# Second-layer expert weights on chip, chosen by a register on TensorE; first-layer weights in one smaller load, rounded for three products from block 11

**Trace summary.** One profiled execution on the slowest core, in us unless ns is written; L12 is line 12 of the kernel. 1 busy time (PEld: TensorE's weight loads), 2 busy tenths in 40 slices (PEclk: granted clock), 3 DMA queues, 4 the chain that ended last, 5 costly groups with the idle time before them and its releaser, 6 DMA issues.

```text
span 481.2 us, 8129 instructions
## 1 busy us (share of the span) xinstructions
PE 438.7 (91%) x2608; PEld 344.8 (72%) x2608; DVE 302.7 (63%) x899; ACT 268.4 (56%) x530; POOL 162.8 (34%) x164
## 2 busy tenths in 40 slices
PE   3999999999999999999999989887998899999930
PEld 2777667677677677677777755886987899999830
DVE  3555857967967967869869986444622132237784
ACT  2764565666566657656656643663443454545581
POOL 2102002043044044034124230645755545545540
PEclk9999999999999999999999999989999999999985
DMA  8920000000000000000000008756875878699543
GB/s 221 326 70 1 2 1 0 1 22 13 12 24 17 8 24 22 2 22 23 10 16 22 19 29 249 232 155 185 249 229 171 242 220 263 209 314 320 146 135 110
DMA packets 34442, 52.19 MB, mean 108 GB/s; under 512 B 4943, under 2 KB 24788, under 8 KB 34272
## 3 DMA queue, kind: packets, MB, share of 16 engines
q1 hardware_dynamic: 25136, 40.72, 28.4%
q0 software_dynamic: 4544, 8.54, 5.0%
q10 hardware_dynamic: 4720, 2.42, 1.7%
HBM read 39.82 MB, written 12.75 MB: 109 GB/s over the span
## 4 chain that ended last, share of the span: by engine, by line
PE 79%; DVE 7%; issue 3%; another core or an unknown queue 3%; DMA 3%; ACT 1%; POOL 1%; ACTq 1%; POOLq 0%; DVEq 0%; SPq 0%
PE psO L532 12%; PE psA L640 10%; PE psG L649 7%; PE psA L434 6%; PE psA L436 6%; PE psA L435 6%; PE psA L511 5%; PE psS L649 4%; PE psA L579 3%; PE psG L434 3%; PE psG L523 3%; PE psG L554 3%; PE psG L435 3%; PE psG L436 3%
## 5 line engine op out<-in xcount | busy, mean ns | idle before, releaser
L390 POOL DMA_INDIRECT expert_rows<-rows,pos x64 | 62.7, 980 | 115.2 <-DVE pos L1023 93.2
L415 POOL DMA_INDIRECT expert_results<-q_act,kT x56 | 55.3, 988 | 45.4 <-DVE q_act L1140 29.8
L532 PE MATMUL psO<-qn,mixed 128*128 128x512 f32 x128 | 65.5, 598 | 0.0
L668 ACT ACTIVATE kT<-psA,bf_col 128x512 f32<-128x512 f32 x64 | 43.9, 687 | 37.4 <-PE psA L436 32.2
L668 ACT ACTIVATE q_act<-psA,bf_col 128x512 f32<-128x512 f32 x64 | 44.0, 689 | 26.3 <-PE psA L436 21.0
L1054 DVE TENSOR_TENSOR qn<-q_act,psG 128x512 f32<-128x512 f32 x64 | 42.9, 682 | 5.3 <-PE psG L523 5.3
L819 DVE TENSOR_TENSOR k_lo<-psA,k_hi 128x512 fp32r<-128x512 f32 x64 | 43.7, 686 | 2.6 <-ACT k_hi L668 2.0
L511 PEld LDWEIGHTS psA<-cst,kT 128*128 128x128 f32 x256 | 31.0, 141 | 15.1 <-ACT kT L668 7.3
L640 PE MATMUL psA<-r_rest,xT_raw 128*128 128x256 f32 x168 | 40.7, 386 | 0.6 <-ACT r_rest L668 0.6
L434 PE MATMUL psA<-xT_hi,wk_hi 128*128 128x512 f32 x64 | 41.2, 644 | 0.0
L511 PE MATMUL psA<-cst,kT 128*128 128x128 f32 x256 | 38.6, 273 | 1.8 <-DVE k_lo L819 1.4
(11 more groups left out here) (180 smaller groups left out, 920.3 us busy)
## 6 DMA issues: line engine op xcount, KB each, us to landing
xT_raw<-w SPq DMA_DIRECT2D x21, 578.0 KB
x_raw<-w SPq DMA_DIRECT2D x18, 578.0 KB
kT<-expert_rows SPq DMA_DIRECT2D x28, 132.0 KB
x<-expert_results SPq DMA_DIRECT2D x4, 512.0 KB
xT_raw<-xT SPq DMA_DIRECT2D x1, 1792.0 KB, 11.0
q_act<-wqkvT SPq DMA_DIRECT2D x3, 512.0 KB, 7.7
rn<-expert_rows SPq DMA_DIRECT2D x11, 132.0 KB
expert_rows<-zeros SPq DMA_DIRECT2D x9, 132.0 KB, 16.1
```

The source lines that it names most:

```text
L390: pool.indirect_dma_start(xs, bass.IndirectOffsetOnAxis(ap=pos_2[o % 2][:, j, k:k + 1], axis=0), rows_2[o % 2][:, j, k, :], None).then_inc ...
L415: pool.indirect_dma_start(ys, bass.IndirectOffsetOnAxis(ap=xrow[r][:, c, D:D + 1].bitcast(I32), axis=0), yrow[u][:, c, :], None, bounds_ch ...
L532: mm(psO[:, :], mixed[:, c, :], qn[:, c % 4, :], start=c == 0, stop=c == CH - 1).then_inc(o_pe, 1)
L668: return act.activation(out_, in_, func, **kw)
```

**Timings so far.**

- time, median of three: 485.14 us (484.4 to 485.52)
- profiled execution: 483.02 us, span 481.2 us
- TensorE matmul busy: 438.7 us (91%)
- VectorE busy: 302.7 us (63%)
- ScalarE busy: 268.4 us (56%)
- GpSimd busy: 162.8 us (34%)
- DMA, mean over the span: 108 GB/s, 52.19 MB
- share of TensorE in the chain that ended last: 79%

**Reference program.**

```python
q, k = relu(q @ W_f + b_f), relu(k @ W_f + b_f)
kv = einsum('bhnd,bhne->bhde', k, v)
out = einsum('bhnd,bhde->bhne', q, kv) / (einsum('bhnd,bhd->bhn', q, k.sum(2))[..., None] + 1e-6)
x = layernorm(x + out.transpose(0, 2, 1, 3).reshape(B, N, H * D) @ W_out + b_out)
p, idx = top_k(softmax(x @ gate_w.T), 2)
h = gelu(x @ w1[idx] + b1[idx])              # 128 -> 512 of each chosen expert
y = h @ w2[idx] + b2[idx]                    # 512 -> 128
x = layernorm(x + sum(y * p))
```

**Patch.** The second-layer weights of all eight experts (2 MB) are loaded once, into the space of x after its last use. Before each second layer TensorE loads the block's expert into a register (`choose`) and addresses its weights by it. The rest of an expert's weights (first layer, both biases) is copied at the start into a compact DRAM tensor, so that a block's load is one row of 644 columns instead of 1156; it has ten slots instead of six. From block 11 on, ScalarE rounds the block's first-layer weights (`weight_hi`), VectorE makes the remainder (`weight_lo`) and that of the rows, and the first layer becomes three fp32r products. Some of the statistics and norms of finished sequences are done at other blocks.

```diff
-W_ROW = F + FC + FC * D + D
+W_ROW = F + FC + D
+W_SLOTS = 10
+SPLIT = 11
-FETCH = {31: 0, 32: 1, 33: 2, 34: 3, 37: 4, 38: 5}
-STAT_AT = {31: 0, 32: 1, 33: 2, 35: 3, 37: 4, 38: 5, 40: 6}
-CHAIN_AT = {36: (0, 4), 39: (4, 6), 40: (6, 7)}
-NORM_AT = {37: 0, 38: 1, 39: 2}
+FETCH = {30: 0, 31: 1, 33: 2, 34: 3, 37: 4, 38: 5}
+STAT_AT = {30: 0, 32: 1, 34: 2, 36: 3, 38: 4, 39: 5, 40: 6}
+CHAIN_AT = {37: ((0, 4),), 40: ((4, 6), (6, 7))}
+NORM_AT = {38: 0}
...
+            sp.dma_start(wb[:, :, 0:F + FC], w12[:, :, 0:F + FC]).then_inc(wb_in, 16)
+            sp.dma_start(wb[:, :, F + FC:], w12[:, :, F + FC + FC * D:]).then_inc(wb_in, 16)
+            sp.wait_ge(x_l, B)
+            sp.wait_ge(x_h, B)
+            sp.dma_start(w2_all.rearrange("p (e n) -> p e n", e=E), w12[:, :, F + FC:F + FC + FC * D].rearrange("e p n -> p e n")).then_inc(w2_in, 16)
+            sp.wait_ge(wb_in, 32)
...
             def load_weights(n):
                 expert = sp.value_load(tabi[0:1, 0, n:n + 1], min_val=0, max_val=E - 1)
-                sp.dma_start(w_raw[n % SLOTS], w12[ds(expert, 1), :, :].rearrange("a p n -> (a p) n")).then_inc(e_w[n % SLOTS], 16)
+                if n >= W_SLOTS:
+                    sp.wait_ge(e_y, n - W_SLOTS + 1)
+                sp.dma_start(w_raw[n % W_SLOTS], wb[ds(expert, 1), :, :].rearrange("a p n -> (a p) n")).then_inc(e_w[n % W_SLOTS], 16)
...
-            for n in range(SLOTS):
+            for n in range(W_SLOTS):
+                if n == 7:
+                    sp.wait_ge(e_T, 1)
                 load_rows(n)
                 load_weights(n)
...
+            def choose(n):
+                if n == 0:
+                    pe.wait_ge(w2_in, 16)
+                if n in (0, EARLY):
+                    pe.wait_ge(table, 2 if n == 0 else 4)
+                return pe.value_load(tabi[0:1, 0, n:n + 1], min_val=0, max_val=E - 1)
...
+                if n >= SPLIT:
+                    pe.wait_ge(e_Tl, n - SPLIT + 1)
+                    pe.wait_ge(e_wl, n - SPLIT + 1)
                 for c in range(FC):
+                    if n >= SPLIT:
+                        w = slice(v * F + c * P, v * F + (c + 1) * P)
+                        three(psH[v][:, c, :], wq_hi[:, w], wq_lo[:, w], xT_hi[:, at], xT_lo[:, at]).then_inc(e_up, 1)
+                        continue
                     mm(psH[v][:, c, :], w_raw[u][:, c * P:(c + 1) * P], rows_T[:, at], start=True, stop=True).then_inc(e_up, 1)
...
-                        last = mm(psY2[bank_of(n)][:, t, :], hT[v][:, c, t * P:(t + 1) * P], w2_raw[n % SLOTS][:, c, :], start=c == 0, stop=c == FC - 1)
+                        last = mm(psY2[bank_of(n)][:, t, :], hT[v][:, c, t * P:(t + 1) * P], w2_all[:, ds(expert * (FC * D) + c * D, D)], start=c == 0, stop=c == FC - 1)
...
                 if n >= 2:
-                    second_layer(n - 2)
+                    second_layer(n - 2, expert)
+                if 1 <= n <= NBLK:
+                    expert = choose(n - 1)
...
+            def weight_hi(n):
+                v, u = n % 2, n % W_SLOTS
+                act.wait_ge(e_w[u], 16 * (n // W_SLOTS) + 16)
+                if n >= SPLIT + 2:
+                    act.wait_ge(e_up, FC * (n - 1))
+                hi(wq_hi[:, v * F:(v + 1) * F], w_raw[u][:, 0:F]).then_inc(e_wh, 1)
...
-                    hi(rows_T[:, v * BLK:(v + 1) * BLK], psX2[bank_of(n)], scale=2.0).then_inc(e_Th, 1)
+                    to = rows_T if n < SPLIT else xT_hi
+                    hi(to[:, v * BLK:(v + 1) * BLK], psX2[bank_of(n)], scale=2.0).then_inc(e_Th, 1)
+                if SPLIT <= n + 1 < NBLK:
+                    weight_hi(n + 1)
                 if n >= 1:
                     gelu(n - 1)
...
+            def weight_lo(n):
+                v, u = n % 2, n % SLOTS
+                dve.wait_ge(e_wh, n - SPLIT + 1)
+                lo(wq_lo[:, v * F:(v + 1) * F], w_raw[n % W_SLOTS][:, 0:F], wq_hi[:, v * F:(v + 1) * F]).then_inc(e_wl, 1)
...
             for n in range(NBLK + 2):
+                if SPLIT <= n < NBLK:
+                    at = slice(n % 2 * BLK, (n % 2 + 1) * BLK)
+                    dve.wait_ge(e_Th, n + 1)
+                    dve.scalar_tensor_tensor(xT_lo[:, at], psX2[bank_of(n)], 2.0, xT_hi[:, at].bitcast(F32), ALU.mult, ALU.subtract).then_inc(e_Tl, 1)
+                if SPLIT <= n + 1 < NBLK:
+                    weight_lo(n + 1)
                 if n >= 2:
                     result(n - 2)
```

More of the change, by code:

```diff
@@ L123, in sem @@
             return ctx.enter_context(nc.semaphore(name))
+        wb = nc.dram_tensor("expert_weights", [E, P, W_ROW], F32, kind="Internal").ap()
         xs = nc.dram_tensor("expert_rows", [XS_ROWS, ROW], F32, kind="Internal").ap()
@@ L139, in program @@
         wk_hi, wk_lo = sb("wk_hi", [P, HD], F32R), sb("wk_lo", [P, HD], F32R)
+        w_more = sb("w_more", [P, 5 * W_ROW])
         vo = sb("vo", [P, H * D])
@@ L209, in program @@
                 for space, fit in ((kT_space, 7), (rn_space, ROW_SLOTS - 7)) for u in range(fit)]
[L210 to L213, removed]
+        w_raw = [space[:, u * W_ROW:(u + 1) * W_ROW] for space in (xT_raw[:, :], w_more[:, :]) for u in range(W_SLOTS // 2)]
+        b2_bc = [w[:, None, F + FC:].broadcast_to([P, 2, D]) for w in w_raw]
+        w2_all = x_raw[:, :, :].rearrange("p c d -> p (c d)")
         x1_space = x1[:, :, :].rearrange("p c d -> p (c d)")
@@ L252, in program @@
         e_x, e_w, e_out = ([sem(f"{n}{u}") for u in range(ROW_SLOTS)] for n in ("e_x", "e_w", "e_out"))
-        e_T, e_Th, e_up, e_gelu, e_down, e_y0, e_y1, e_y = (
-            sem(n) for n in ("e_T", "e_Th", "e_up", "e_gelu", "e_down", "e_y0", "e_y1", "e_y"))
+        e_T, e_Th, e_Tl, e_wh, e_wl, e_up, e_gelu, e_down, e_y0, e_y1, e_y = (
+            sem(n) for n in ("e_T", "e_Th", "e_Tl", "e_wh", "e_wl", "e_up", "e_gelu", "e_down", "e_y0", "e_y1", "e_y"))
+        wb_in, w2_in = sem("wb_in"), sem("w2_in")
         in_xr0, in_fold_q, in_fold_v, tab_step = (sem(n) for n in ("in_xr0", "in_fold_q", "in_fold_v", "tab_step"))
@@ L343, in wait_stored @@
                     sp.wait_ge(e_out[u], 32 * ((blocks_ - 1 - u) // ROW_SLOTS + 1))
-            for n in range(SLOTS, NBLK):
+            for n in range(W_SLOTS, NBLK):
                 if 11 <= n < 15:
@@ L359, in _ @@
                 load_rows(n)
-                sp.wait_ge(e_y, n - SLOTS + 1)
                 load_weights(n)
@@ L626, in turn_rows @@
                     pe.wait_ge(e_Th, before(n))
+                    if before(n) > SPLIT:
+                        pe.wait_ge(e_Tl, before(n) - SPLIT)
                 for c in range(2):
@@ L629, in turn_rows @@
                 last.then_inc(e_T, 1)
+            def choose(n):
[4 more added lines that the diff above has]
+                return pe.value_load(tabi[0:1, 0, n:n + 1], min_val=0, max_val=E - 1)
             def first_layer(n):
                 v = n % 2
-                u = n % SLOTS
+                u = n % W_SLOTS
                 pe.wait_ge(e_Th, n + 1)
-                pe.wait_ge(e_w[u], 16 * (n // SLOTS) + 16)
+                pe.wait_ge(e_w[u], 16 * (n // W_SLOTS) + 16)
                 if n >= 2:
@@ L638, in first_layer, with second_layer @@
                 at = slice(v * BLK, (v + 1) * BLK)
+                if n >= SPLIT:
+                    pe.wait_ge(e_Tl, n - SPLIT + 1)
+                    pe.wait_ge(e_wl, n - SPLIT + 1)
                 for c in range(FC):
+                    if n >= SPLIT:
+                        w = slice(v * F + c * P, v * F + (c + 1) * P)
+                        three(psH[v][:, c, :], wq_hi[:, w], wq_lo[:, w], xT_hi[:, at], xT_lo[:, at]).then_inc(e_up, 1)
+                        continue
                     mm(psH[v][:, c, :], w_raw[u][:, c * P:(c + 1) * P], rows_T[:, at], start=True, stop=True).then_inc(e_up, 1)
-            def second_layer(n):
+            def second_layer(n, expert):
                 v = n % 2
@@ L786, in gelu @@
             def gelu(n):
-                v, u = n % 2, n % SLOTS
-                act.wait_ge(e_w[u], 16 * (n // SLOTS) + 16)
+                v, u = n % 2, n % W_SLOTS
+                act.wait_ge(e_w[u], 16 * (n // W_SLOTS) + 16)
                 for c in range(FC):
@@ L811, in _ @@
                     last_norm(NORM_AT[n])
-            for g in range(3, B):
+            for g in range(1, B):
                 last_norm(g)
@@ L1136, in result @@
                     dve.wait_ge(e_out[(n - SLOTS) % ROW_SLOTS], 32 * ((n - SLOTS) // ROW_SLOTS + 1))
-                dve.tensor_tensor(yrow[u][:, :, :], psY2[bank_of(n)], b2_bc[u], ALU.add).then_inc(e_y0, 1)
+                dve.tensor_tensor(yrow[u][:, :, :], psY2[bank_of(n)], b2_bc[n % W_SLOTS], ALU.add).then_inc(e_y0, 1)
                 dve.wait_ge(e_y0, n + 1)
@@ L1182, in _ @@
                 if n in CHAIN_AT:
-                    last_chain(*CHAIN_AT[n])
+                    for groups in CHAIN_AT[n]:
+                        last_chain(*groups)
             for h in range(2):
```

**Forecast.** It took weight transfers to bound the blocks between 310 and 390 us and TensorE to set the pace from 390 us on. The sum was 485 - 12 - 9 + 6 = 470 us, range 456 to 484.

**After the run.** Run time went up by 1.6%.

The changed kernel takes 494.55 us (median of ten runs, 489.08 to 498.1) beside 485.16 us of the kernel before. Three of these ten runs lie over 1.5% above the fastest and count as slow, so the median of the other seven, 493.4 us, is what the text compares from here on. The ratio of these runs to the kernel before is 1.0165, 95% interval 1.0126 to 1.0204. The kernel is 8.2 us slower by the medians, where 470 us and a gain were predicted. The profiled execution took 496.12 us with a span of 494.3 us.

The account below looks back on a forecast made before the run.

Parts of the forecast that it names:

- The first blocks are bound by weight transfers, so a smaller load gives 12 us: Between 310 and 390 us: a block moves 594 KB instead of 842 KB, 2.7 us; credits 12 of 16 us.
- about 16 us were there to gain: Between 310 and 390 us: 113 missing matmul instructions, at 26 a block and about 3.6 us a block.
- The 330 KB of the new load: Load per expert block: 516 + 128 columns, 330 KB, beside 578 KB of weights before.
- Rounded products save 0.33 us a block on TensorE: First layer from block 11 on: twelve rounded products take 1.4 us instead of 1.73; 9 us over 28 blocks.
- ScalarE and VectorE are half idle and so take the new work for nothing: Rounding work in the blocks: ScalarE 0.6 us and VectorE 1.1 us, both about half idle; no time charged.
- the predicted 9: Gain in us from rounded first-layer products: 0.33 us less in each of 28 blocks from block 11 on.
- The register load on TensorE costs 6 us: Register load and address work, a whole first layer ahead of use: 0.15 us a block, 6 us.
- The strongest way to the other side: Register load drains TensorE: 1.1 us over 39 blocks, 43 us, outweighs 25 us of savings; about 503 us; slower 0.18.
- The early copies and the 2 MB load fall into idle time: Early weight copies and the 2 MB load fall where the DMA engines idle; no time charged.
- The tail keeps its chain: At the kernel's end: the chain stays as it was; no gain or cost in the sum.

**Why the prediction was wrong.**

The prediction was 470 us and a gain; the kernel takes 493.4 us (the median used here; 494.55 over all ten runs) beside 485.16, 1.65% longer.

**The main cause.** The rounding loses time because it was put into a chain of signals (semaphores by which one engine tells another that it is done) that come late beside GpSimd's indirect stores. Four kernels, with and without the rounding under either kind of store, show that it takes both. With the indirect stores the changed kernel takes 493.4 us with rounding and 486.7 us without: the rounding loses 6.7 us. With the same results stored by plain transfers from ScalarE's queue (in the order of the blocks, not of the tokens) it takes 466.66 us with rounding and 469.79 us without: it gains 3.1 us. So the stores' form costs 16.9 us without rounding and 26.7 us with it; the 9.8 us between them are what the rounding gives away, and 9.8 - 3.1 = 6.7 is the measured loss (the kernel before took 485.04 to 485.37 us beside these runs). With the plain stores in SyncE's queue instead, between the loads, the rounding still lost 3.5 us (471.53 and 468.06 us); there ScalarE waited 18.6 us for loads of weights, against 0.2 us with the stores in its own queue. What the stores do is in the timelines: while GpSimd issues four or more indirect transfers 0.30 us apart, what TensorE has finished by the profile reaches VectorE and ScalarE up to 4.2 us late in the stretches read, and both go on about a microsecond behind the last transfer. In the kernel before, the first layer needs one answer after such a pause, ScalarE's copy of the rows. In the kernel after it needs two in a row, the high half on ScalarE and the remainder on VectorE; and ScalarE's rounding of the weights, which waits for a whole first layer, stands ahead of the GELU (4.81 us of waiting in one case, with second layers 6.3 us apart instead of 3.44). In the stretches read, each stall lets the stores of two blocks come together, and so makes the next burst of four. That it takes stores and rounding together is measured. How the chain carries the loss is read from the timelines and not shown by a run of its own: the rounding's work alone (485.65 us) and its products alone (485.74 us), both without TensorE's wait for the halves, took 0.6% and 0.8% more than the kernel before (482.94 us there).

Point by point:

- **The first blocks are bound by weight transfers, so a smaller load gives 12 us: wrong.** This step failed first. The DMA share of 0.62 to 0.81 beside an idle TensorE was read as cause, though in the trace of the kernel before no wait of a compute engine between 300 and 465 us was put down to a load. The kernel before with plain stores, and still 578 KB of weights a block, kept TensorE busy for 19.92 of 20 us at a DMA share of 0.85 and took 469.11 us; its one longer wait for a load was 2.36 us. So about 16 us were there to gain, as the prediction reckoned, but not by smaller loads. Those idle microseconds were late signals: 87.6 us of waits without a known releaser on VectorE and ScalarE between 300 and 465 us, 0.6 us with plain stores. The changed kernel without rounding has the smaller loads and takes 486.7 us beside 485.37 (ratio 0.9996 to 1.0051). (The 330 KB of the new load were counted in other units than the 578 KB of the old; the trace has 322 KB, which changes nothing in the sum.)
- **Rounded products save 0.33 us a block on TensorE: nearly right.** The pace where nothing disturbs it is 3.44 us a block instead of 3.73, 0.29 us less, and 4.9 us in the 17 blocks from 10 to 27 once the stores are plain (58.5 and 63.4 us).
- **ScalarE and VectorE are half idle and so take the new work for nothing: wrong, and this is what turned the sign.** Their busy share was no measure of how soon they answer. With plain stores from ScalarE's queue the same engines took the same work, and TensorE was busy for 20.00 of 20 us; so the share was not the limit there. The work was put at nothing, and with GpSimd's stores the rounding measured a loss of 6.7 us. By the timelines it stands in line between TensorE's transposes and TensorE's first layer, where late signals are paid. In the traces this loss lies in the last eleven blocks, where statistics and norms share the engines: 48.3 us with rounding and 40.9 without, while the blocks from 10 to 27 took 67.4 and 67.5 us. With plain stores from ScalarE's queue these last blocks still took 41.0 us with rounding and 39.4 without, so that 3.1 us are left of the predicted 9.
- **The register load on TensorE costs 6 us: wrong, it shows no cost.** The transposes behind a second layer start 1.79 us after it with the register load in the order, and 1.78 us in the kernel before, and without the rounding the changed kernel's blocks run 3.73 us apart where nothing disturbs them, as in the kernel before. The strongest way to the other side, a drain of TensorE at each register load with 503 us, was the wrong mechanism for the right side.
- **The early copies and the 2 MB load fall into idle time: right in the traces read.** Block 0's second layer came 5.0 us later than before (310.4 and 305.4 us). But TensorE's instructions were already 3.1 us late at 19 us, and the first copy was issued at 25.61 us; while the copies ran, up to 44 us, TensorE fell back by another 0.1 us, and by less than 0.1 us beside the 2 MB load (issued at 258.57 us). For the other 1.8 us, most of them between 280 us and that block, no cause is shown. The granted clock reached its upper level at 19.3 us instead of 11.0; it did so for good at 16.3 us in a kernel without the copies, so starts differ between executions.
- **The tail keeps its chain: right.** From the last second layer to the end it is 18.5 us, and was 18.6.

The Trainium skill ("DMA: Bandwidth & Descriptors", section "SWDGE vs HWDGE vs iDMA") says that transfers issued from GpSimd have their descriptors made by software on that engine, and those from SyncE and ScalarE by hardware. The runs agree that the two kinds differ here: plain stores from either queue left 0.6 to 3.3 us of waits without a known releaser, GpSimd's indirect ones 62.4 us in the changed kernel and 87.6 in the kernel before. Plain and indirect, and the issuing engine, were changed together, so which of the two matters stays open. Open is also through which part TensorE is held up: behind one burst it stood still for 0.67 us in the middle of a first layer (until 429.70 us, 0.95 us behind the last transfer), so that not only the way of its signals may be slow.

**What to carry to other kernels.**

Before an idle engine is put down to bytes, its waits should be followed one step back: a waiter that starts microseconds after its producer's shown end, on two engines in the same moment, pointed at signals and not at transfers here. New work for a half-idle engine is priced by where it stands in the order between two steps of the bound engine, not by busy share alone. Where GpSimd scatters from within a main loop, it is worth looking for late signals before the arithmetic is made faster; here plain stores from another queue took them away, and in one trace pairs of transfers with 1.17 us between them went by without harm.

**What the hardware showed unexpectedly.**

While GpSimd issues four or more indirect transfers back to back, what TensorE has finished by the profile reaches VectorE and ScalarE late: pairs with 1.17 us between them went by with ScalarE starting 0.25 us behind TensorE's transposes, bursts of four and of five came with 2.4 and 4.1 us (394.23 to 396.64 and 309.65 to 313.72). With the indirect stores gone, the unchanged arithmetic of the kernel before took 469.11 us instead of 485.37, five times what the rounding gained at best (3.1 us).

The idle time costs a second time. Behind a stall the 16 instructions of a second layer took 3.24 and 3.58 us instead of 1.95: the granted clock had fallen from the upper of its two levels, 2.4 GHz, to the lower, 1.2 GHz, for a part of such stretches (0.91 in their mean), while it stood at 1.00 in every stretch from 310 to 410 us both in the kernel before with plain stores and in the changed kernel with plain stores from ScalarE.
